# A recommendation tower on one core: shared squares and idle passes in the first group, the top's first layer among the last banks, dense rows in one pass

## The chip, the core and the metric

The kernel runs on one core of a Trainium2 chip. The metric is the device time of one execution in microseconds. Time before: median 926.73 us of three runs (924.47 to 926.83).

## What is computed

For each of 512 rows, 32 embedding vectors of 32 numbers are looked up. A two-layer interaction network (CIN) works on them, and a three-layer perceptron, the "top", on its sums and on 16 dense inputs:

```python
e = stack([tbl_f[ids[:, f]] for f in range(32)], axis=1)          # (512, 32, 32)
x0 = prev = e
for W in (filter_0, filter_1):                                    # 128 maps each
    z = einsum('bhd,bmd->bhmd', x0, prev).reshape(b, h * m, d)
    prev = relu(einsum('bpd,pn->bnd', z, W[0]))
    outs.append(prev)
z = sum(concatenate(outs, axis=1), axis=-1)                       # (512, 256)
h = relu(concatenate([z, dense_ctx], axis=1) @ W_top1 + b_top1)   # 272 -> 512
h = relu(h @ W_top2 + b_top2)                                     # 512 -> 256
y = h @ W_top3                                                    # 256 -> 1
```

## The kernel before, in words

The 512 rows are four tiles of 128, and the 32 positions `d` of a vector are taken four at a time: 32 groups, eight for each tile. fp32 products run as fp32r passes of TensorE (PE) on a high and a low part of each operand, so a product is three passes: high by high, high by low, low by high. The order of the work on each engine is written out by hand, as one program per engine; semaphores tie them together.

- **First layer of a group.** `make_tail`, `x_high_part`, `x_low_part`, `tail_high_part` and `tail_low_part` stage the group's embeddings and some products of them with their low parts. `turn` (L256) transposes them on PE into the bank `ps_u`, `evacuate` (L456) copies them to `xt` on ScalarE (ACT). `pair_sums` (L267) makes sums of pairs in four quarters `kq`; `square` (L460) squares each in its bank and copies it as a high part `z_hi`, `low_square` (L602) subtracts that on VectorE (DVE) for the low part `z_lo`. `tail_layer1` and `pairs_layer1` (L275, L280) multiply with the first filter into the bank `ps_c1`. `high_part` (L469) and `low_part` (L610) take the relu out of it as `c1_hi` and `c1_lo`, and `add_s1` sums it.
- **Second layer of a group.** A group has four chunks (one `d` each) of eight banks. Four banks of a chunk go to ScalarE (`act_bank`, ring of three banks), four to VectorE (`dve_bank`, ring of three), the latter two chunks behind (`BEHIND`). A bank is three passes of 512 columns (`products_bank`, L288). ScalarE scales its banks into `prod`, GpSimd (POOL) adds those up, and VectorE's `chunk_bank` (L657) adds its banks to the sum, four instructions a bank.
- **Steps.** A group is 16 steps `s` on each engine, and the tables `SUMS_AT`, `L1_AT` and `TURN_AT` (L40 to L42) say at which step the first layer of the next group, and the turn of the one after, are slipped in.
- **The opening.** The gathers of the first tile come one after the other on GpSimd. The preparation (filters split, dense rows turned by `transpose` at L383 after all seven loads of `mlp_in`) lies beside them. From the 28th gather on PE runs 16 warm-up passes (L392), whose results nobody reads. Then come the turn, the pair sums, the tail and, quarter by quarter, the first layer of group 0, and the turn of group 1.
- **The end.** In the last group the features of the first three tiles (`EARLY`, 384 columns) are turned and copied (`turn_features`, `copy_features`). After the last banks PE runs the top for them: `mlp_first` (four blocks of three fp32 products: the dense rows at L348, two halves of the features at L349 and L350), `mlp_second` (eight products), `mlp_third` (two). Then the same for the last tile (`LATE`, 128 columns), whose features need VectorE's `finish` and `fold_tile` first. ScalarE does the relus and copies.

Of the kernel before, what the change touches and what calls it, by code (L numbers as in the profile page):

```python
# [7 lines left out]
BATCH, FIELDS, DIM, MAPS = 512, 32, 32, 128  # L8
DENSE, HID1, HID2 = 16, 512, 256
P = 128  # L10
# [31 lines left out]
TURN_AT = 12  # L42
X_HIGH_AT, T_HIGH_AT, HIGH_AT = 0, 4, 13
# [5 lines left out]
WARM_UPS, WARM_AFTER = 16, 28  # L49
# [5 lines left out]
def mlp_part(tiles):  # L55
    return 0 if tiles == EARLY else 1

# [13 lines left out]
def cin_tower(nc, dense, ids, tables, w_top1, b_top1, w_top2, b_top2, w_top3, w0_a, w0_b, w1, out):  # L71
# [3 lines left out]
    with ExitStack() as ctx:  # L75
# [12 lines left out]
        z_lo = sb("z_lo", [P, Z_LO_RING, D_GROUP * P], f32r)  # L88

# [30 lines left out]
        wt1_d = sb("wt1_d", [DENSE, HID1])  # L120
# [5 lines left out]
        dense_t = sb("dense_t", [DENSE, BATCH])  # L126
# [26 lines left out]
        dense_turned, dense_ready = map(sem, ("dense_turned", "dense_ready"))  # L153
# [3 lines left out]
        W0_DMAS, MLP_DMAS = 4, 7  # L157
# [8 lines left out]
        def _(sp):  # L166
            sp.dma_start(ids_sb[:, :, :], ids.rearrange("(t p) f -> p t f", p=P)).then_inc(ids_in, 16)
            sp.dma_start(w1_raw[:, :, :], w1.rearrange("(h m) n -> m h n", m=MAPS)).then_inc(w1_in, 16)

            sp.dma_start(wt1[:, :, :], w_top1[0:2 * P, :].rearrange("(k p) n -> p k n", p=P)).then_inc(mlp_in, 16)  # L170
            sp.dma_start(wt1_d[:, :], w_top1[2 * P:2 * P + DENSE, :]).then_inc(mlp_in, 16)
# [7 lines left out]
            sp.dma_start(dense_sb[:, :, :], dense.rearrange("(t p) f -> p t f", p=P)).then_inc(mlp_in, 16)  # L179
# [75 lines left out]
        def _(pe):  # L255
# [24 lines left out]
            def pairs_layer1(n, kq):  # L280
                low = z_lo[:, (KQ * n + kq) % Z_LO_RING, :]
                pe.wait_ge(squared, 2 * (KQ * n + kq + 1))
# [27 lines left out]
            def group(g):  # L310
                pe.wait_ge(hi_ready, g + 1)
                for s in range(STEPS):
                    chunk, i = D_GROUP * g + s // STEPS_CHUNK, s % STEPS_CHUNK
                    act_bank(chunk, i)
                    if g + 1 < GROUPS:
                        if s in SUMS_AT:
                            pair_sums(g + 1, SUMS_AT[s])
                        if s in L1_AT:
                            if L1_AT[s] == 0:
                                tail_layer1(g + 1)  # L320
                            pairs_layer1(g + 1, L1_AT[s])
# [16 lines left out]
            def mlp_first(tiles, hidden):  # L338
                part, cols = mlp_part(tiles), slice(tiles.start * P, tiles.stop * P)
                n = cols.stop - cols.start  # L340
                pe.wait_ge(mlp_copied, part + 1)
                if part:
                    pe.wait_ge(stt_done, STT_CHUNK * CHUNKS)
                for m in range(HID1 // P):
                    if m == 2 and not part:
                        pe.wait_ge(products, STEPS * GROUPS)
                    maps, bank = slice(m * P, (m + 1) * P), hidden[m]
                    nc.tensor.matmul(bank[:, 0:n], wt1_d[:, maps], dense_t[:, cols], start=True, stop=False)  # L348
                    nc.tensor.matmul(bank[:, 0:n], wt1[:, 0, maps], f1[:, cols], start=False, stop=False)  # L349
                    nc.tensor.matmul(bank[:, 0:n], wt1[:, 1, maps], f2[:, cols], start=False, stop=True).then_inc(h1_full, 1)  # L350

            def mlp_second(tiles, hidden):
                part, cols = mlp_part(tiles), slice(tiles.start * P, tiles.stop * P)
                n = cols.stop - cols.start
                for m in range(HID2 // P):
                    for k in range(HID1 // P):
                        if m == 0:
                            pe.wait_ge(h1_ready, HID1 // P * part + max(k, 1) + 1)
                        last = nc.tensor.matmul(hidden[m][:, 0:n], wt2[:, k, m * P:(m + 1) * P], h1[:, k, cols],  # L359
                                                start=k == 0, stop=k == HID1 // P - 1)  # L360
                    last.then_inc(h2_full, 1)
# [19 lines left out]
            pe.wait_ge(mlp_in, 16 * MLP_DMAS)  # L381
            for t in range(TILES):
                last = nc.tensor.transpose(banks[3][0:DENSE, t * P:(t + 1) * P], dense_sb[:, t, :], ident[:, :])  # L383
# [360 lines left out]
```

## Time and profile before

| what | value |
|---|---|
| median of three runs | 926.73 us (924.47 to 926.83) |
| the profiled execution's own time | 926.38 us |
| its span, first to last instruction | 924.6 us |
| mean granted clock of PE | 0.998 |
| PE busy | 875.9 us (95%) |
| PE weight loads busy | 707.8 us (77%) |
| DVE busy | 755.5 us (82%) |
| ACT busy | 768.6 us (83%) |
| POOL busy | 737.5 us (80%) |

The span is what the trace shows; 1.8 us of the execution's time lie around it. Busy shares are means over the opening (gathers, until about 46 us), the 32 groups and the end, which have different limits. The granted clock is given as a share of 2.4 GHz: 1.00 is that, 0.50 is 1.2 GHz. Times in all views count from the start of the span.

### The profile page before, as it was taken

To read this page: it belongs to the slowest core of one execution; us is meant where nothing else is said; L and a number is where in the kernel's file an instruction comes from. 1 tells how busy PE (TensorE), PEld (TensorE's weight loads), DVE (VectorE), ACT (ScalarE), POOL (GpSimd) and SP (SyncE) were. 2 spreads that over 40 slices of the span, in tenths; PEclk is the share of its full clock that TensorE was granted. 3 is DMA by queue.
4 is the path that set the end of the run, shared out by engine and by line. 5 is a ranking of instruction groups with operands and counts; after the bars stand their busy time and mean duration, and the time that the engine had idled before them with its cause. 6 is when DMAs were issued, how large, how long until landed. Compare 5 with 4: busy or idle time off the path is not lost.

```text
span 924.6 us, 14304 instructions
## 1 busy us (share of the span) xinstructions
PE 875.9 (95%) x3868; PEld 707.8 (77%) x3868; DVE 755.5 (82%) x2366; ACT 768.6 (83%) x2460; POOL 737.5 (80%) x608
## 2 busy tenths in 40 slices
PE   1279999999999999999999999999999999999999
PEld 0157888888888788888888778888888878888865
DVE  4028888888888988888888988888888998888891
ACT  2179988998898889889988889899898888988852
POOL 6779888988888889888888888877777777777660
PEclk9999999999999999999999999999999999999999
DMA  6000000000000000000000000000000000000000
GB/s 177 13 11 3 4 3 4 4 4 3 4 3 4 2 4 4 4 3 4 2 4 4 3 4 3 4 3 1 2 1 0 1 1 1 1 0 1 1 1 0
DMA packets 9337, 6.87 MB, mean 7 GB/s; under 512 B 4279, under 2 KB 7959, under 8 KB 9256
## 3 DMA queue, kind: packets, MB, share of 16 engines
q0 software_dynamic: 4096, 2.11, 1.5%
q1 hardware_dynamic: 4002, 3.28, 1.3%
q8 instruction: 30, 0.49, 0.2%
q10 hardware_dynamic: 1158, 0.57, 0.2%
q14 instruction: 51, 0.42, 0.1%
HBM read 5.95 MB, written 0.00 MB: 6 GB/s over the span
## 4 chain that ended last, share of the span: by engine, by line
PE 87%; DVE 5%; POOL 3%; issue 2%; ACT 2%; DMA 1%; ACTq 0%
PE bank L292 24%; PE bank L296 23%; PE bank L293 23%; POOL sb_emb L188 3%; PE bank L272 3%; PE bank L286 3%; PE bank L283 3%; PE bank L284 3%; DVE sb_acc L676 3%; PE bank L264 1%; DVE sb_w0m L654 1%; ACT sb_prod L489 1%; PE bank L359 1%; PE bank L278 1%; PE bank L349 1%
## 5 line engine op out<-in xcount | busy, mean ns | idle before, releaser
L489 ACT ACTIVATE sb_prod<-bank,sb_emb 128x128 f32<-128x128 f32 x2048 | 576.6, 376 | 86.5 <-PE bank L296 84.2
L676 DVE SCALAR_TENSOR_TENSOR sb_acc<-bank,sb_emb,sb_acc 128x128 f32<-128x128 f32 x1792 | 502.4, 341 | 46.8 <-PE bank L296 46.5
L292 PE MATMUL bank<-sb_w_hi,sb_c_hi 128*128 128x512 f32 x1024 | 403.5, 394 | 2.6 <-DVE sb_acc L676 1.7
L296 PE MATMUL bank<-sb_w_hi,sb_c_lo 128*128 128x512 f32 x1024 | 399.6, 390 | 0.0
L293 PE MATMUL bank<-sb_w_lo,sb_c_hi 128*128 128x512 f32 x1024 | 399.4, 390 | 0.0
L197 POOL TENSOR_TENSOR sb_gpair<-sb_prod 128x1024 f32<-128x1024 f32 x128 | 307.5, 2402 | 109.8 <-ACT sb_prod L489 109.8
L292 PEld LDWEIGHTS bank<-sb_w_hi,sb_c_hi 128*128 128x128 f32 x1024 | 192.5, 188 | 46.4 <-DVE sb_acc L676 6.3
L296 PEld LDWEIGHTS bank<-sb_w_hi,sb_c_lo 128*128 128x128 f32 x1024 | 192.2, 188 | 41.7 <-DVE sb_c_lo L612 0.4
L293 PEld LDWEIGHTS bank<-sb_w_lo,sb_c_hi 128*128 128x128 f32 x1024 | 192.6, 188 | 39.5
L200 POOL TENSOR_TENSOR sb_gsum<-sb_gpair 128x512 f32<-128x512 f32 x128 | 175.8, 1374 | 10.0
L188 POOL DMA_INDIRECT sb_emb<-tbl,sb_ids x128 | 123.2, 962 | 28.2 <-issue 15.5
L607 DVE TENSOR_TENSOR sb_z_lo<-bank,sb_z_hi 128x512 fp32r<-128x512 f32 x128 | 88.3, 690 | 37.9 <-ACT sb_z_hi L467 37.0
L205 POOL TENSOR_TENSOR sb_gfold<-sb_gsum 128x256 f32<-128x256 f32 x128 | 94.8, 741 | 10.0
L676 DVE SCALAR_TENSOR_TENSOR sb_acc<-bank,sb_emb,sb_gfold 128x128 f32<-128x128 f32 x256 | 77.9, 345 | 23.1 <-PE bank L296 21.9
L463 ACT ACTIVATE bank<-bank 128x512 f32<-128x512 f32 x128 | 80.5, 629 | 0.6 <-PE bank L272 0.6
L467 ACT ACTIVATE sb_z_hi<-bank 128x512 fp32r<-128x512 f32 x128 | 76.6, 599 | 4.1
L272 PE MATMUL bank<-sb_xt,sb_pick 112*128 112x512 f32 x128 | 50.8, 401 | 4.2 <-DVE sb_z_lo L607 3.5
L286 PE MATMUL bank<-sb_z_lo,sb_w0q_hi 128*128 128x512 f32 x128 | 50.7, 396 | 1.8 <-DVE sb_z_lo L607 1.8
L283 PE MATMUL bank<-sb_z_hi,sb_w0q_hi 128*128 128x512 f32 x128 | 50.7, 396 | 0.4 <-ACT sb_z_hi L467 0.4
L284 PE MATMUL bank<-sb_z_hi,sb_w0q_lo 128*128 128x512 f32 x128 | 50.5, 394 | 0.0
L272 PEld LDWEIGHTS bank<-sb_xt,sb_pick 112*128 112x128 f32 x128 | 23.9, 188 | 11.6 <-DVE sb_z_lo L607 6.1
L286 PEld LDWEIGHTS bank<-sb_z_lo,sb_w0q_hi 128*128 128x128 f32 x128 | 24.4, 191 | 7.6 <-DVE sb_z_lo L607 2.3
(78 smaller groups left out, 396.6 us busy)
## 6 DMA issues: line engine op xcount, KB each, us to landing
sb_emb<-tbl,sb_ids POOLq DMA_INDIRECT x128, 2.4
sb_wt<-W_top SPq DMA_DIRECT2D x2, 512.0 KB
sb_w0m<-w_a ACTq DMA_DIRECT2D x1, 256.0 KB
sb_w0m_b<-w_b ACTq DMA_DIRECT2D x1, 256.0 KB
sb_ids<-ids SPq DMA_DIRECT2D x1, 64.0 KB, 3.0
sb_wt_d<-W_top SPq DMA_DIRECT2D x1, 32.0 KB
sb_dense<-dense_ctx SPq DMA_DIRECT2D x1, 32.0 KB
sb_w0t<-w_a ACTq DMA_DIRECT2D x1, 24.0 KB
```

Source lines behind the costliest of these rows:

```text
L188: nc.gpsimd.indirect_dma_start(out=emb[:, t, f, :], out_offset=None, in_=tables[f], in_offset=bass.IndirectOffsetOnAxis(ap=ids_sb[:, t, f: ...
L197: nc.gpsimd.tensor_tensor(out=gpair[:, :], in0=both[:, 0:2 * BANK], in1=both[:, 2 * BANK:4 * BANK], op=ALU.add).then_inc(sums, 1)
L200: nc.gpsimd.tensor_tensor(out=gsum[:, :], in0=gpair[:, 0:BANK], in1=gpair[:, BANK:2 * BANK], op=ALU.add).then_inc(sums, 1)
L205: nc.gpsimd.tensor_tensor(out=gfold[:, chunk % FOLD_RING, :], in0=gsum[:, 0:BANK // 2], in1=gsum[:, BANK // 2:BANK], op=ALU.add).then_inc( ...
L272: nc.tensor.matmul(sums_bank(n, kq)[:, :], pick[0:ROWS, kq, :], xt[0:ROWS, n % 2, :], start=True, stop=True).then_inc(summed, 1)
L286: nc.tensor.matmul(ps_c1[:, :], w0q_hi[:, kq, :], low, start=False, stop=kq == KQ - 1).then_inc(l1_steps, 1)
L292: nc.tensor.matmul(bank[:, :], hi, w1_hi[:, cols], start=True, stop=False)
L293: nc.tensor.matmul(bank[:, :], hi, w1_lo[:, cols], start=False, stop=False)
L296: nc.tensor.matmul(bank[:, :], lo, w1_hi[:, cols], start=False, stop=True).then_inc(full, 1)
L489: last_product = nc.scalar.activation(prod[:, k % PROD_RING, cols], bank[:, cols], ACT.Copy, scale=emb[:, t, h, d0 + c:d0 + c + 1])
L607: nc.vector.tensor_tensor(out=z_lo[:, k % Z_LO_RING, :], in0=bank[:, :], in1=z_hi[:, kq, :].bitcast(f32), op=ALU.subtract).then_inc(low_sq ...
L676: nc.vector.scalar_tensor_tensor(out=so_far, in0=bank[:, j * MAPS:(j + 1) * MAPS], scalar=emb[:, t, h, d:d + 1], in1=before, op0=ALU.mult, ...
```

## The change

- **Squares of group 0.** ScalarE squares quarters 0 to 2, VectorE quarter 3 (`SQUARED_BY_DVE`): it copies the bank to `gsum`, multiplies bank by copy into the bank and copies that to `z_hi`. All low parts of group 0 have a buffer of their own (`first_low`), and PE runs all high passes first (order 0, 3, 1, 2), then the low ones (3, 0, 1, 2).
- **Idle passes.** `keep_warm` runs passes whose results nobody reads, into `ps_dve[0]`: 18 instead of 16 at the start, 3 after the turn, 2 after the tail, 2 after the second quarter's high passes.
- **Group 1's staging.** Its high parts on ScalarE come after all squares, its low parts on VectorE after group 0's low part; turn and evacuation move into step 1 of group 0, and the sums and products of its first layer to the steps of `FIRST_SUMS_AT` and `FIRST_L1_AT`. The waits on `squared` count two less, as group 0 has one square fewer on ScalarE.
- **Dense rows in one pass.** The 16 rows of the dense inputs and of their weights are stored three times (high, low, high against high, high, low), so that one fp32r product of 48 rows takes the place of an fp32 one of 16. The splitting is done in the preparation; their two loads come right after the second filter's on SP's queue, and ScalarE waits for them first.
- **The top among the last banks.** After each second of the last eight VectorE banks PE runs one block of the early first layer. The late features are turned between the two halves of the early second layer, and the late first layer comes ahead of the early third.

```diff
+SQUARED_BY_DVE, FIRST_HIGHS, FIRST_LOWS = 3, (0, 3, 1, 2), (3, 0, 1, 2)
+FIRST_TURN_AT, FIRST_SUMS_AT, FIRST_L1_AT = 1, {2: 0, 4: 1, 6: 2, 9: 3}, {6: 0, 8: 1, 10: 2, 13: 3}
-WARM_UPS, WARM_AFTER = 16, 28
+WARM_UPS, WARM_AFTER = 18, 28
...
 # SP
+            sp.dma_start(dense_sb[:, :, :], dense.rearrange("(t p) f -> p t f", p=P)).then_inc(dense_in, 16)
+            repeated = bass.AP(w_top1.tensor, w_top1.offset + 2 * P * HID1, [[0, 3], [HID1, DENSE], [1, HID1]])
+            sp.dma_start(wt1_d[:, :], repeated).then_inc(dense_in, 16)
             sp.dma_start(wt1[:, :, :], ...)
...
 # PE, opening
+            keep_warm(WARM_UPS)
             turn(0)
+            keep_warm(3)
             for kq in range(KQ):
                 pair_sums(0, kq)
             tail_layer1(0)
-            for kq in range(KQ):
-                pairs_layer1(0, kq)
-            turn(1)
+            keep_warm(2)
+            for i, kq in enumerate(FIRST_HIGHS):
+                if kq == SQUARED_BY_DVE:
+                    pe.wait_ge(first_squared, 3)
+                else:
+                    pe.wait_ge(squared, 2 * (kq + 1))
+                nc.tensor.matmul(ps_c1[:, :], w0q_hi[:, kq, :], z_hi[:, kq, :], start=False, stop=False)
+                nc.tensor.matmul(ps_c1[:, :], w0q_lo[:, kq, :], z_hi[:, kq, :], start=False, stop=False)
+                if i == 1:
+                    keep_warm(2)
+            for i, kq in enumerate(FIRST_LOWS):
+                pe.wait_ge(low_squared, i + 1)
+                nc.tensor.matmul(ps_c1[:, :], w0q_hi[:, kq, :], first_low(kq), start=False,
+                                 stop=i == KQ - 1).then_inc(l1_steps, 1)
...
 # PE, end
             for chunk in range(CHUNKS - BEHIND, CHUNKS):
                 for i in range(STEPS_CHUNK):
                     dve_bank(chunk, i)
-            mlp_first(EARLY, banks[0:4])
-            mlp_second(EARLY, banks[0:4])
+                    if i % 2 == 1:
+                        mlp_first(EARLY, banks[0:4], 2 * (chunk - CHUNKS + BEHIND) + i // 2)
+
+            mlp_second(EARLY, banks[0:4], 0)
             turn_features(LATE, banks[3])
+            mlp_second(EARLY, banks[0:4], 1)
+            for m in range(HID1 // P):
+                mlp_first(LATE, banks[4:8], m)
             mlp_third(EARLY, banks[2])
...
 # ACT
+            act.wait_ge(dense_in, 16 * DENSE_DMAS)
...
-            for kq in range(KQ):
+            for kq in range(SQUARED_BY_DVE):
                 square(0, kq)
-                if kq == 1:
-                    x_high_part(1)
-                    tail_high_part(1)
+            x_high_part(1)
+            tail_high_part(1)
             high_part(0)
-            evacuate(1)
...
 # DVE
+            for kq in FIRST_LOWS:
+                if kq == SQUARED_BY_DVE:
+                    bank = sums_bank(0, kq)
+                    dve.wait_ge(summed, kq + 1)
+                    nc.vector.tensor_copy(gsum[:, :], bank[:, :]).then_inc(first_squared, 1)
+                    dve.wait_ge(first_squared, 1)
+                    nc.vector.tensor_tensor(out=bank[:, :], in0=bank[:, :], in1=gsum[:, :], op=ALU.mult).then_inc(first_squared, 1)
+                    dve.wait_ge(first_squared, 2)
+                    nc.vector.tensor_copy(z_hi[:, kq, :], bank[:, :]).then_inc(first_squared, 1)
+                    dve.wait_ge(first_squared, 3)
+                else:
+                    dve.wait_ge(squared, 2 * (kq + 1))
+                first_low_square(kq)
+            low_part(0)
             x_low_part(1)
             tail_low_part(1)
-            for kq in range(KQ):
-                low_square(0, kq)
-            low_part(0)
             add_s1(0)
```

Three places show what moves. The first is PE in the opening, from the warm-ups to the first layer of group 0 (`sb_w_hi` with `sb_ident_r` is a warm-up or idle pass, `sb_pick` the pair sums, `sb_z_hi` and `sb_z_lo` the quarters). Before:

```order
L392 MATMUL bank<-sb_w_hi,sb_ident_r 128x512 x16
L264 MATMUL bank<-sb_ident_r,sb_xn 112x128 x4
L272 MATMUL bank<-sb_xt,sb_pick 128x512 x4
L278 MATMUL bank<-sb_xt,sb_w0t_r 128x512
L283 MATMUL bank<-sb_z_hi,sb_w0q_hi 128x512
L284 MATMUL bank<-sb_z_hi,sb_w0q_lo 128x512
L286 MATMUL bank<-sb_z_lo,sb_w0q_hi 128x512
```

The last three stand there four times, and then the turn of group 1 and the first bank. Of the change, up to the first bank's first pass, with the repeated high passes left out:

```order
L422 MATMUL bank<-sb_w_hi,sb_ident_r 128x512 x18
L288 MATMUL bank<-sb_ident_r,sb_xn 112x128 x4
L422 MATMUL bank<-sb_w_hi,sb_ident_r 128x512 x3
L296 MATMUL bank<-sb_xt,sb_pick 128x512 x4
L302 MATMUL bank<-sb_xt,sb_w0t_r 128x512
L422 MATMUL bank<-sb_w_hi,sb_ident_r 128x512 x2
L436 MATMUL bank<-sb_z_hi,sb_w0q_hi 128x512
L437 MATMUL bank<-sb_z_hi,sb_w0q_lo 128x512
...
L442 MATMUL bank<-sb_z_lo_first,sb_w0q_hi 128x512
L442 MATMUL bank<-sb_z_lo,sb_w0q_hi 128x512 x2
L442 MATMUL bank<-sb_z_lo_first,sb_w0q_hi 128x512
L316 MATMUL bank<-sb_w_hi,sb_c_hi 128x512
```

The high passes of all quarters (with two idle passes after the second pair) now stand ahead of all low ones, and no turn stands ahead of the first bank.

The second is VectorE in the opening, after the tails of group 1 (`sb_tail_raw`). Before:

```order
L588 TENSOR_TENSOR sb_tail_raw<-sb_emb 128x64
L593 TENSOR_TENSOR sb_xn<-sb_emb,sb_xn 128x4x32
L598 TENSOR_TENSOR sb_xn<-sb_tail_raw,sb_xn 128x4x16
L607 TENSOR_TENSOR sb_z_lo<-bank,sb_z_hi 128x512 x4
L612 SCALAR_TENSOR_TENSOR sb_c_lo<-bank,sb_c_hi 128x512
```

Of the change:

```order
L649 TENSOR_TENSOR sb_tail_raw<-sb_emb 128x64
L772 COPY sb_gsum<-bank 128x512
L774 TENSOR_TENSOR bank<-bank,sb_gsum 128x512
L776 CAST sb_z_hi<-bank 128x512
L761 TENSOR_TENSOR sb_z_lo_first<-bank,sb_z_hi 128x512
L761 TENSOR_TENSOR sb_z_lo<-bank,sb_z_hi 128x512 x2
L761 TENSOR_TENSOR sb_z_lo_first<-bank,sb_z_hi 128x512
L673 SCALAR_TENSOR_TENSOR sb_c_lo<-bank,sb_c_hi 128x512
L654 TENSOR_TENSOR sb_xn<-sb_emb,sb_xn 128x4x32
L659 TENSOR_TENSOR sb_xn<-sb_tail_raw,sb_xn 128x4x16
```

Three operations of the square are new, and group 1's low parts stand behind `c1_lo` of group 0.

The third is PE at the end of the last banks. Of the change, from the last bank but one to the late first layer's first block:

```order
L316 MATMUL bank<-sb_w_hi,sb_c_hi 128x512
L317 MATMUL bank<-sb_w_lo,sb_c_hi 128x512
L320 MATMUL bank<-sb_w_hi,sb_c_lo 128x512
L376 MATMUL bank<-sb_dense_t,sb_wt_d_r 128x384
L377 MATMUL bank<-sb_f,sb_wt 128x384
L378 MATMUL bank<-sb_f,sb_wt 128x384
L386 MATMUL bank<-sb_w_raw,sb_wt 128x384 x4
L361 MATMUL bank<-sb_ident,sb_w0m 128x128
L386 MATMUL bank<-sb_w_raw,sb_wt 128x384 x4
L376 MATMUL bank<-sb_dense_t,sb_wt_d_r 128x128
L377 MATMUL bank<-sb_f,sb_wt 128x128
L378 MATMUL bank<-sb_f,sb_wt 128x128
```

Three more such blocks of 384 columns stand between the pairs of banks ahead of this; before, all four came after the last bank, the second layer was one run of eight, and the third layer stood between it and the late first layer.

## Rows read from the trace of the kernel before

**Rows 1.** Windows of stretches in groups 0 and 1: us, busy us by engine (instructions), PEclk, DMA

```profile
60.00:63.00 3.00, 2.13 (x9) 1.21 (x8) 0.69 (x1) 2.97 (x12) 1.52 (x3) 1.00 0.07 11
70.50:75.00 4.50, 4.50 (x20) 3.73 (x21) 3.14 (x11) 4.47 (x16) 4.04 (x3) 1.00 0.03 4
83.40:109.50 26.10, 26.10 (x119) 21.51 (x118) 22.64 (x73) 23.43 (x78) 23.18 (x20) 1.00 0.02 4
```

**Rows 2.** Timeline of PE, opening: start, us, engine, line, shapes, [idle before <-releaser]

```profile
40.98 5.94 PE L392 MATMUL bank<-sb_w_hi,sb_ident_r 128*128 128x512 f32 x16 [21.11 <-DMA sb_emb<-tbl,sb_ids]
...
48.28 1.19 PE L272 MATMUL bank<-sb_xt,sb_pick 112*128 112x512 f32 x4 [0.69 <-ACT sb_xt L458]
...
52.64 0.80 PE L286 MATMUL bank<-sb_z_lo,sb_w0q_hi 128*128 128x512 f32 x1 [1.83 <-DVE sb_z_lo L607]
...
53.66 0.63 PE L284 MATMUL bank<-sb_z_hi,sb_w0q_lo 128*128 128x512 f32 x1
54.08 0.63 PE L286 MATMUL bank<-sb_z_lo,sb_w0q_hi 128*128 128x512 f32 x1
```

**Rows 3.** Windows, the same columns: the granted clock in the opening

```profile
52.20:52.40 0.20, 0.00 (x0) 0.00 (x0) 0.20 (x1) 0.20 (x1) 0.20 (x1) 0.50 0.00 0
```

**Rows 4.** Timeline of DVE, opening: work on whole banks

```profile
51.90 1.28 DVE L607 TENSOR_TENSOR sb_z_lo<-bank,sb_z_hi 128x512 fp32r<-128x512 f32 x2
...
57.83 0.68 DVE L620 TENSOR_SCALAR sb_s<-bank 128x512 f32<-128x512 f32 x1
```

**Rows 5.** Timeline of ACT, opening and group 0

```profile
50.54 0.60 ACT L467 ACTIVATE sb_z_hi<-bank 128x512 fp32r<-128x512 f32 x1
...
56.59 0.60 ACT L471 ACTIVATE sb_c_hi<-bank 128x512 fp32r<-128x512 f32 x1 [2.71 <-PE bank L286]
57.08 0.59 ACT L458 ACTIVATE sb_xt<-bank 112x512 fp32r<-112x512 f32 x1
58.51 1.14 ACT L489 ACTIVATE sb_prod<-bank,sb_emb 128x128 f32<-128x128 f32 x4 [0.83 <-PE bank L296]
...
76.87 0.62 ACT L458 ACTIVATE sb_xt<-bank 112x512 fp32r<-112x512 f32 x1
```

**Rows 6.** Timeline of PE: the first DVE bank of chunk 126

```profile
891.96 0.39 PE L292 MATMUL bank<-sb_w_hi,sb_c_hi 128*128 128x512 f32 x1
892.18 0.39 PE L293 MATMUL bank<-sb_w_lo,sb_c_hi 128*128 128x512 f32 x1
```

**Rows 7.** Chain that ended last, after the last bank: start, us, engine, line, count

```profile
899.81 0.84 PE bank L348 x2
...
909.11 5.16 PE bank L359 x16
...
914.38 1.38 PE bank L368 x4
915.76 0.41 PE bank L348 x2
...
919.98 1.85 PE bank L359 x16
```

**Rows 8.** Timeline of DVE after its last bank

```profile
901.92 0.69 DVE L630 TENSOR_TENSOR sb_c<-sb_acc 128x512 f32<-128x512 f32 x1
...
903.83 0.29 DVE L654 TENSOR_TENSOR sb_w0m<-sb_s_half 128x128 f32<-128x128 f32 x1
```

**Rows 9.** Timeline of ACT in the top

```profile
914.31 0.58 ACT L527 ACTIVATE sb_w_raw<-bank,sb_bt 128x384 f32<-128x384 f32 x1 [2.00 <-PE bank L359]
...
921.86 0.37 ACT L527 ACTIVATE sb_w_raw<-bank,sb_bt 128x128 f32<-128x128 f32 x1 [0.53 <-PE bank L359]
```

**Rows 10.** Timelines of PE and ACT before the first group: preparation

```profile
18.84 1.02 PE L383 MATMUL bank<-sb_ident,sb_dense 128*16 128x128 f32 x4 [0.52 <-DMA sb_dense<-dense_ctx]
...
14.77 1.64 ACT L428 ACTIVATE bank<-sb_w_raw 128x512 fp32r<-128x512 f32 x3 [9.22 <-DMA sb_w_raw<-w]
...
26.89 0.57 ACT L431 ACTIVATE sb_dense_t<-bank 16x512 f32<-16x512 f32 x1
```

More of the change, by code:

```diff
@@ L56, in mlp_part, with sums_at, l1_at @@
     return 0 if tiles == EARLY else 1
+def sums_at(g):
+    return SUMS_AT if g else FIRST_SUMS_AT
+def l1_at(g):
+    return L1_AT if g else FIRST_L1_AT
 def gathers_at(g, c):
@@ L314, in group @@
                     act_bank(chunk, i)
+                    if g == 0 and s == FIRST_TURN_AT:
+                        turn(1)
                     if g + 1 < GROUPS:
[L316 to L319, printed above, removed]
+                        if s in sums_at(g):
+                            pair_sums(g + 1, sums_at(g)[s])
+                        if s in l1_at(g):
+                            if l1_at(g)[s] == 0:
                                 tail_layer1(g + 1)
-                            pairs_layer1(g + 1, L1_AT[s])
+                            pairs_layer1(g + 1, l1_at(g)[s])
                     if g + 2 < GROUPS and s == TURN_AT:
@@ L336, in turn_features, with mlp_first @@
                 last.then_inc(mlp_turned, 1)
-            def mlp_first(tiles, hidden):
+            def mlp_first(tiles, hidden, m):
                 part, cols = mlp_part(tiles), slice(tiles.start * P, tiles.stop * P)
                 n = cols.stop - cols.start
[L341 to L350, printed above, removed]
@@ L352, in mlp_second @@
-            def mlp_second(tiles, hidden):
+                if m == 0:
+                    pe.wait_ge(mlp_copied, part + 1)
+                    if part:
+                        pe.wait_ge(stt_done, STT_CHUNK * CHUNKS)
+                    else:
+                        pe.wait_ge(mlp_in, 16 * MLP_DMAS)
+                if m == 2 and not part:
+                    pe.wait_ge(products, STEPS * GROUPS)
+                maps, bank = slice(m * P, (m + 1) * P), hidden[m]
+                nc.tensor.matmul(bank[:, 0:n], wt1_d_r[:, maps], dense_t[:, cols], start=True, stop=False)
@@ L353, in mlp_second @@
+                nc.tensor.matmul(bank[:, 0:n], wt1[:, 0, maps], f1[:, cols], start=False, stop=False)
+                nc.tensor.matmul(bank[:, 0:n], wt1[:, 1, maps], f2[:, cols], start=False, stop=True).then_inc(h1_full, 1)
+            def mlp_second(tiles, hidden, m):
                 part, cols = mlp_part(tiles), slice(tiles.start * P, tiles.stop * P)
                 n = cols.stop - cols.start
[L355 to L361, printed above, removed]
+                for k in range(HID1 // P):
+                    if m == 0:
+                        pe.wait_ge(h1_ready, HID1 // P * part + max(k, 1) + 1)
+                    last = nc.tensor.matmul(hidden[m][:, 0:n], wt2[:, k, m * P:(m + 1) * P], h1[:, k, cols],
+                                            start=k == 0, stop=k == HID1 // P - 1)
+                last.then_inc(h2_full, 1)
@@ L380, in _ @@
             last.then_inc(diag_summed, 1)
[L381 removed]
+            pe.wait_ge(dense_staged, 1)
             for t in range(TILES):
[L383 removed]
+                last = nc.tensor.transpose(banks[3][0:DENSE_ROWS, t * P:(t + 1) * P].bitcast(f32r), dense_n[:, t, :], ident_r[:, :])
             last.then_inc(dense_turned, 1)
@@ L390, in _, with keep_warm @@
             pe.wait_ge(most_gathered, 16 * WARM_AFTER)
-            for _ in range(WARM_UPS):
-                nc.tensor.matmul(ps_c1[:, :], ident_r[:, :], w1_hi[:, 0:BANK], start=True, stop=True)
+            def keep_warm(passes):
+                for _ in range(passes):
+                    nc.tensor.matmul(ps_dve[0][:, :], ident_r[:, :], w1_hi[:, 0:BANK], start=True, stop=True)
+            keep_warm(WARM_UPS)
             turn(0)
+            keep_warm(3)
             for kq in range(KQ):
@@ L492, in group @@
                     if g + 1 < GROUPS:
-                        if s in SUMS_AT:
-                            square(g + 1, SUMS_AT[s])
+                        if s in sums_at(g):
+                            square(g + 1, sums_at(g)[s])
                         if s == HIGH_AT:
                             high_part(g + 1)
+                    if g == 0 and s == FIRST_TURN_AT:
+                        evacuate(1)
                     if g + 2 < GROUPS:
```

52 lines of the change are left out of this document (38 added, 14 removed).

## The prediction

> **What bounds the kernel now.** I read the windows first: through a middle group PE is busy for all of its 26.10 us [rows 1]. The work there isn't touched, so time can only be won before PE runs dense and after its last bank. In group 0 PE is busy 2.13 of 3 us while ScalarE is busy 2.97, and from 70.5 on PE is full again [rows 1]: whatever delays ScalarE at the start of group 0 delays everything behind it.
>
> The timeline of the opening shows how group 0 comes to start. Four pair sums end at 49.47 (48.28 + 1.19); then PE stands idle 1.83 us for VectorE's first low part and only starts at 52.64 [rows 2]. In that wait the granted clock falls from 1.00 to 0.50, that is from 2.4 to 1.2 GHz [rows 3], and the next passes start 0.42 us apart (53.66 to 54.08) [rows 2], where a pass in the full-clock stretch takes 0.22 (891.96 to 892.18) [rows 6]. ScalarE gets the finished layer at 56.59 and begins products at 58.51 [rows 5].
>
> The chain behind the last bank shows the other end: twelve fp32 products of the top's first layer alone, 899.81 to 909.11, then the second layer (5.16), the third (1.38) and the same again for the last tile [rows 7]. Before that, in the last eight VectorE banks, PE keeps waiting for a ring slot: it starts them at 891.96 [rows 6] and is done at 899.81, 7.85 us for 8 x 3 x 0.22 = 5.3 us of passes.
>
> **The preparation costs nothing as long as its cover holds.** ScalarE now waits for the dense rows before it does anything else. In the trace the dense rows, last of seven loads, were there by 18.84; ScalarE's splitting of the second filter ran from 14.77 to 27.46 [rows 10]. Moved back to start at 18.84 it ends at 31.5; VectorE's four new small operations, each below the 0.68 of a whole bank [rows 4], bring 34.3 at most. The first warm-up waits for a gather until 40.98 [rows 2]: 6.7 us spare. From there on delay would count one for one. The dense loads move ahead of the top's weights on SP's queue; those are wanted only in the top.
>
> **The opening's chain, 1.8 us shorter.** Two more warm-up passes end 0.44 later at 0.22 each, of which the turn's own wait takes part: 0.2 (between 0 and 0.84 at the low clock). So VectorE gets its sum at 49.67. Its row of work is a copy out of the bank, a product, a copy to the high part and four low parts. Low parts take 0.64 each (1.28 for two), a single-input operation from a bank 0.68 [rows 4]. No row shows VectorE writing into a bank it reads; nearest is the 0.64 to 0.69 of those rows, not below 0.5 and hardly above twice. 3 x 0.68 + 4 x 0.64 + four hand-overs of about 0.03 are 4.7: 54.4. PE's last low pass, 0.4 long, ends at 54.8, where before ScalarE took over at 56.59. ScalarE isn't late for it: its second square is split by 51.14 (50.54 + 0.60) [rows 5], the third a pair later, near 52.5, and VectorE wants it at 53.8. PE's eight high passes and four idle ones fit into the time from the sums at 49.7 on, provided they run at 0.22. Staging of group 1 on VectorE, which stood between, comes later under PE's first banks.
>
> **What it gives back, 0.6 us.** Turn and evacuation of group 1 move from the gap before the first product into step 1. The evacuation ran at 57.08, in ScalarE's wait for its first product at 58.51: free [rows 5]. It now lies among ScalarE's products, where ScalarE is the bound: 0.62, as the same operation takes at 76.87 [rows 5]. PE has room for the turn there. The sums of group 1 come at steps 2, 4, 6, 9 instead of 0, 3, 6, 9, the last two where they were. The opening so wins 1.2, kept because PE is dense from 70.5 on (now 69.3). Ends: minus 0.6, if VectorE's three new operations cost twice, and plus 1.8.
>
> **The idle passes.** What a row shows: after 1.83 us of idle, on top of shorter waits, the clock had fallen [rows 2, 3]. Now the longest wait is some 1.1 us (PE waits from about 50.6 for VectorE's square at 51.7) with two passes on its far side. I take it that the clock stays.
>
> **The top, 3.6 us shorter.** One first-layer map block costs (909.11 - 899.81) / 4 = 2.33, of which the dense pass is 0.84 [rows 7]. As one pass of 384 columns it takes three quarters of 0.22, 0.17, and something for changing between the two kinds of pass: 0.25. No row shows that mix; the ends are 0.17 and the old 0.84. A block is then 1.74. Four blocks and eight banks (0.66 each) are 12.2 us of PE without a wait, since the ring is no longer ahead of VectorE: 891.96 to 904.2. VectorE trailed PE by 2.1 at the end (901.92 against 899.81) and can't trail more now; its four closing operations take 2.2 (901.92 to 904.12) [rows 8], so its features are there by about 906.8. PE does the first half of the second layer (2.58) meanwhile, to 906.8, then the turn, 0.11 (909.11 + 5.16 to 914.38), and the other half: 909.5.
>
> Here a new wait begins. ScalarE has still the relu (0.58) and the copy of the late features to do, the latter no longer than a relu of 128 columns (0.37) [rows 9]; before, PE's third layer of 1.38 lay over that. So the late first layer starts at 910.5. Its blocks cost (919.98 - 915.76) / 4 = 1.06 with 0.41 for the dense pass [rows 7]; at 0.15 a block is 0.8, four are 3.2: 913.7. The third layer of the early tiles: 915.1. ScalarE copies that result first (at most 0.58) and then does two relus (0.37 and some 0.27 more) before PE may begin the late second layer: about 916.3, another wait of some 1.1. With 1.85 for it: 918.2, where before it ended at 921.83. That is 3.6; with the dense passes no cheaper than now it is 0.2, at their lowest 4.1.
>
> **Sum.** 1.2 + 3.6 = 4.8. The profiled execution took 926.38, 0.35 below the median of the runs shown: 926.4 - 4.8 = **921.6 us**.
>
> **Rivals.**
> A. The clock falls in the opening all the same. For it: the new waits come where it fell before. Against: five more passes sit between the warm-ups and the fall's place, and the waits are shorter. From 51.7 PE then has twelve passes at 0.42, 5.0, to 56.7; the opening loses 0.1 and the evacuation 0.6: 926.4 - 3.6 + 0.7 = 923.5.
> The Trainium skill, "TensorE: Matmul & The Clock Gate", section "A second HAM failure mode: psum-queue depth-cycling", tells of a kernel whose TensorE idles briefly and often between groups of matmuls and so swings between both clocks, losing throughput. By that rule it would be this rival's time; the trace agrees as to the one fall in rows 3, and not in group 0, where PE works 2.13 of 3 us at 1.00 in rows 1.
>
> B. The opening's gain is lost in group 0. PE's first sum of group 1 waits in step 2 for the evacuation of step 1; if ScalarE finds its sums late by 0.4 at steps 2, 4 and 6, 1.2 is gone: 922.8. Against it: PE is ahead of ScalarE by up to three banks there.
>
> C. Slower. The clock falls in the top's two new waits (0.95 and 1.1 us, from 909.5). Behind them lie 3.2 + 1.4 + 1.85 + 0.4, some 6.9 us of passes; at half speed that is up to 6.9 more: 928.5. It turns to a loss once over 4.8 us of them run slow. For it: rows 3. Against: between both waits PE works 4.6 us, and no wait reaches 1.83.
>
> **Chances.** Forecast 0.70, A 0.18, B 0.08, C 0.04. About 0.3% (2.8 us) is what a measurement of this kernel can tell from no change, so the line is at 923.6 to 923.9: the forecast is faster but for 0.04 (a dense pass near its old cost), B nearly whole, A half: faster 0.80, same 0.17, slower 0.03. The range runs from 920.3 (dense passes at their lowest, a full 1.8 in the opening) to 924.3 (A with a dearer dense pass).
>
> **What would show it.** Right: first product on ScalarE near 56.8; PEclk 1.00 through the opening; PE free of waits from its first bank of chunk 126 to the features' copy, then two waits of about 1 us; one dense pass near 0.25. Wrong: PEclk 0.50 before the first bank or in the top; VectorE's product into its bank above 1 us; a dense pass that still costs 0.8; ScalarE waiting in steps 2 to 6 of group 0; a warm-up later than 41.0.

## The result, and the profile after

The changed kernel took **923.83 us** (median of 12 runs, 923.50 to 924.62) beside 926.37 for the kernel before on the same chip (12 runs, 924.47 to 926.83): a ratio of **0.9977**, 95% interval 0.9968 to 0.9986. The interval lies below 1, so it is faster, by 2.5 us where 4.8 were forecast; profiled execution against profiled execution (924.25 and 926.38) by 2.1. The kernel before has two levels: over all comparisons 56 of its 94 runs lie near 926.3 (median 926.34, mean granted clock 0.998 nearly throughout) and 38 near 924.7 (median 924.74, mostly 1.000), and the profile ahead of the prediction is one of the upper level. The change's 12 runs all have 1.000.

The timeline of TensorE in the opening of the change (start, us, engine, line, shapes, idle before it and what ended it):

```profile
40.90 6.83 PE L422 MATMUL bank<-sb_w_hi,sb_ident_r 128*128 128x512 f32 x18 [18.63 <-DMA sb_emb<-tbl,sb_ids]
47.57 0.44 PE L288 MATMUL bank<-sb_ident_r,sb_xn 128*112 128x128 f32 x4
...
48.70 1.19 PE L296 MATMUL bank<-sb_xt,sb_pick 112*128 112x512 f32 x4
...
52.13 0.50 PE L436 MATMUL bank<-sb_z_hi,sb_w0q_hi 128*128 128x512 f32 x1 [0.90 <-DVE sb_z_hi L776]
...
55.85 0.50 PE L316 MATMUL bank<-sb_w_hi,sb_c_hi 128*128 128x512 f32 x1 [0.69 <-ACT sb_c_hi L523]
```

The 1.83 us wait of [rows 2] has become 0.90, and a pass behind it takes 0.50 where one took 0.80. The windows there (the columns of [rows 1]) show the clock at 1.00, against 0.50 in [rows 3]:

```profile
52.00:53.00 1.00, 0.87 (x4) 0.73 (x5) 0.97 (x3) 0.97 (x4) 0.88 (x1) 1.00 0.12 16
54.00:56.00 2.00, 1.31 (x7) 0.76 (x6) 0.77 (x2) 0.60 (x1) 1.39 (x3) 1.00 0.06 8
```

ScalarE takes over the finished first layer (`c1_hi`) at 55.20, 1.39 before [rows 5], and begins products at 57.12 instead of 58.51:

```profile
55.20 0.60 ACT L523 ACTIVATE sb_c_hi<-bank 128x512 fp32r<-128x512 f32 x1 [2.00 <-PE bank L442]
57.12 1.14 ACT L541 ACTIVATE sb_prod<-bank,sb_emb 128x128 f32<-128x128 f32 x4 [1.32 <-PE bank L320]
...
59.46 0.65 ACT L510 ACTIVATE sb_xt<-bank 112x512 fp32r<-112x512 f32 x1
```

But group 0 gives it all back. TensorE at the four sums of group 1, at the first pass of group 1's first layer (L302) and at the first VectorE bank of chunk 126:

```profile
60.15 0.50 PE L296 MATMUL bank<-sb_xt,sb_pick 112*128 112x512 f32 x1 [1.32 <-ACT sb_xt L510]
63.03 0.50 PE L296 MATMUL bank<-sb_xt,sb_pick 112*128 112x512 f32 x1 [0.99 <-DVE sb_z_lo L668]
66.20 0.50 PE L296 MATMUL bank<-sb_xt,sb_pick 112*128 112x512 f32 x1 [1.28 <-DVE sb_z_lo L668]
66.54 0.40 PE L302 MATMUL bank<-sb_xt,sb_w0t_r 112*128 112x512 f32 x1
...
70.87 0.40 PE L296 MATMUL bank<-sb_xt,sb_pick 112*128 112x512 f32 x1
...
892.20 0.39 PE L316 MATMUL bank<-sb_w_hi,sb_c_hi 128*128 128x512 f32 x1
```

The same sums, and that pass (L278), in the kernel before:

```profile
58.31 0.40 PE L272 MATMUL bank<-sb_xt,sb_pick 112*128 112x512 f32 x1
61.54 0.49 PE L272 MATMUL bank<-sb_xt,sb_pick 112*128 112x512 f32 x1 [0.75 <-DVE sb_z_lo L607]
...
62.96 0.39 PE L278 MATMUL bank<-sb_xt,sb_w0t_r 112*128 112x512 f32 x1
...
66.06 0.51 PE L272 MATMUL bank<-sb_xt,sb_pick 112*128 112x512 f32 x1 [0.66 <-DVE sb_z_lo L607]
70.47 0.50 PE L272 MATMUL bank<-sb_xt,sb_pick 112*128 112x512 f32 x1 [0.41 <-DVE sb_z_lo L607]
```

TensorE waits 3.59 us there now and 1.82 before: 1.77 us more, while the fourth sum goes from 11.96 us after the first product (70.47 - 58.51) to 13.75 (70.87 - 57.12), 1.79 more. From the third sum on TensorE runs dense, and the first bank of chunk 126 starts at 892.20, 0.24 *later* than in [rows 6].

So the whole gain comes from the top. The chain that ended last, in the change (start, us, engine, tile, line):

```profile
893.87 0.37 PE bank L376
894.24 0.84 PE bank L377 x2
895.08 0.65 PE bank L378 x2
...
905.44 2.58 PE bank L386 x8
908.13 2.60 PE bank L386 x8
910.75 0.58 ACT sb_w_raw L579
911.55 0.32 PE bank L376
911.87 0.42 PE bank L377 x2
912.51 0.25 PE bank L376
...
915.20 1.40 PE bank L395 x4
916.62 0.48 ACT sb_y L583
917.10 0.51 ACT sb_w_raw L576 x2
917.65 2.07 PE bank L386 x16
...
920.57 0.27 ACT sb_y L583
```

Against [rows 7]: a dense pass of 384 columns takes 0.37 instead of 0.84, one of 128 columns 0.25 instead of 0.41. The timeline lists no wait of TensorE from 892.20 to the end of the early second layer at 910.73, and then two, up to 911.55 and 917.65, which it gives as 0.84 for the features' copy and 1.07 for ScalarE's relus. The last copy starts at 920.57, 28.37 after the first bank of chunk 126, where before it was 30.73 (922.69 by that chain, from 891.96): 2.36 shorter.

### The profile page after: what moved, and what is told of

Read it like the earlier page. It is cut to its first block, busy times and chain, and to the rows that moved or that the text cites. A ratio compares the mean times of both kernels' runs of the same rounds, so it can differ in the third digit from the quotient of the medians.

```text
span 922.4 us, 14311 instructions
## 1 busy us (share of the span) xinstructions
PE 872.2 (95%) x3869; PEld 708.4 (77%) x3869; DVE 759.8 (82%) x2373; ACT 767.4 (83%) x2459; POOL 737.5 (80%) x608
## 4 chain that ended last, share of the span: by engine, by line
PE 89%; DVE 4%; POOL 3%; issue 2%; ACT 1%; DMA 1%
PE bank L316 24%; PE bank L320 24%; PE bank L317 24%; PE bank L296 3%; PE bank L307 3%; PE bank L308 3%; PE bank L310 3%; POOL sb_emb L212 3%; DVE sb_acc L737 2%; PE bank L422 1%; PE bank L288 1%; PE bank L386 1%; PE bank L302 1%; DVE sb_w0m L715 1%; PE bank L377 1%
## 5 line engine op out<-in xcount | busy, mean ns | idle before, releaser
L668 DVE TENSOR_TENSOR sb_z_lo<-bank,sb_z_hi 128x512 fp32r<-128x512 f32 x124 | 85.7, 691 | 35.7 <-ACT sb_z_hi L519 35.7
L307 PE MATMUL bank<-sb_z_hi,sb_w0q_hi 128*128 128x512 f32 x124 | 48.5, 392 | 0.0
L308 PE MATMUL bank<-sb_z_hi,sb_w0q_lo 128*128 128x512 f32 x124 | 48.4, 391 | 0.0
L310 PE MATMUL bank<-sb_z_lo,sb_w0q_hi 128*128 128x512 f32 x124 | 48.4, 390 | 0.0
L308 PEld LDWEIGHTS bank<-sb_z_hi,sb_w0q_lo 128*128 128x128 f32 x124 | 23.4, 189 | 5.0
```

What stands on the lines that cost most here:

```text
L308: nc.tensor.matmul(ps_c1[:, :], w0q_lo[:, kq, :], z_hi[:, kq, :], start=False, stop=False)
L668: nc.vector.tensor_tensor(out=z_lo[:, k % Z_LO_RING, :], in0=bank[:, :], in1=z_hi[:, kq, :].bitcast(f32), op=ALU.subtract).then_inc(low_sq ...
```

## Experiments

Every kernel was timed against the kernel before in five rounds. "Clock" is the mean granted clock of a run; 1.000 is a run without a fall. Ratios are to the kernel before, with a 95% interval. Differences between kernels below are between medians, at clock 1.000 where that is said.

### Where the kernel before has its two levels from

**Six idle passes in the old wait**, in the kernel before, after the second pass of `pairs_layer1`:

```diff
+IDLE = 6
...
+                if n == 0 and kq == 0:
+                    for _ in range(IDLE):
+                        nc.tensor.matmul(ps_dve[0][:, :], ident_r[:, :], w1_hi[:, 0:BANK], start=True, stop=True)
                 pe.wait_ge(low_squared, KQ * n + kq + 1)
```

> The kernel before with one thing added: six passes whose result is not used, put on TensorE after the second sum pass of the first bank in the first group, where the trace of before waits 1.83 us. Theory (the upper of before's two levels, 926.4, is the clock falling in that wait, the lower, 924.6, is the same work without the fall): every run at the lower level, 924.3 to 925.1, mean granted clock 1.000, ratio to before near 0.998. Rival (the two levels come from somewhere else, the wait in the opening does not decide them): still two levels, median near 926.4. Second rival (the six passes themselves delay the sums): all runs at 925.2 to 926.

924.77 us (11 runs, 924.30 to 925.42), ratio 0.9989 (0.9980 to 0.9998): only the lower level is left (ten runs have clock 1.000; one has 0.989, at 924.74, and is no slower). TensorE's timeline:

```profile
49.84 1.55 PE L288 MATMUL bank<-sb_w_hi,sb_ident_r 128*128 128x512 f32 x6
51.87 0.50 PE L290 MATMUL bank<-sb_z_lo,sb_w0q_hi 128*128 128x512 f32 x1 [0.48 <-DVE sb_z_lo L611]
...
55.15 0.50 PE L296 MATMUL bank<-sb_w_hi,sb_c_hi 128*128 128x512 f32 x1 [0.42 <-ACT sb_c_hi L475]
```

The wait is 0.48, and the first bank starts at 55.15 with the *old* chain, against 55.85 in the change. Starts counted from the span's start mislead here, though, as the warm-ups do not end at the same time: the turn starts at 46.28 in this execution and at 47.57 in the change's. From the start of the pair sums to `c1_hi` the chain takes 8.31 us in the kernel before (48.28 to 56.59), 7.02 with these idle passes (47.48 to 54.50) and 6.50 in the change (48.70 to 55.20). So of the 1.8 us that the prediction had booked for a shorter chain, 1.3 are the clock and 0.5 the shared squares.

**Without the idle passes**, in the change: `keep_warm(3)` and both `keep_warm(2)` removed, 16 warm-ups. **16 warm-ups**, in the change: `WARM_UPS = 16` alone.

> The change without its seven idle passes between the opening's steps, and with 16 warm-ups instead of 18: squares still shared, dense rows in one pass, the top's new order. Theory (idle passes, not the shorter chain, keep the clock): the clock falls in most runs between 50 and 55 us, mean granted clock 0.998 there, and these runs take 925.0 to 925.8, the others 923.4 to 924. Rival (the shorter chain leaves no wait long enough, the idle passes do nothing): all runs at 923.2 to 924.2 with 1.000.

> The change with 16 warm-ups instead of 18 and nothing else. Theory (the two warm-ups cost little, since group 0 is what loses the opening's gain): 923.5 to 924.1, as the change. Rival (they hold the turn, 47.57 against operands staged at 46.7, and all that follows it): 922.9 to 923.3.

Without idle passes: 924.40 us (11 runs, 923.39 to 925.51), seven at clock 1.000 and four at 0.998 (925.13 to 925.51). The four are where the theory had the fallen runs, but it expected most runs there and the fall in the opening: in the profiled execution (925.27) the opening keeps 1.00 without idle passes, and the fall is in the top. Its windows (columns as above):

```profile
54.00:55.00 1.00, 0.50 (x1) 0.19 (x1) 0.04 (x1) 0.36 (x1) 0.70 (x2) 1.00 0.16 16
...
913.00:915.00 2.00, 2.00 (x9) 1.61 (x9) 0.00 (x0) 0.00 (x0) 0.00 (x0) 0.58 0.00 0
```

With 16 warm-ups: 923.87 us (11 runs, 923.41 to 925.65), the eight at 1.000 at 923.41 to 924.30 and three at 0.998 at 925.2 and above. At 1.000 the median is 923.47, 0.36 below the change, so the two warm-ups cost about what was forecast (0.2, between 0 and 0.84); in the best version below taking them out gains nothing. So the idle passes suffice against the fall in the opening. That the shorter chain suffices as well is not shown by one execution that kept its clock, as one with the old chain kept it, too (below); where the falls of the unprofiled runs lie is not known.

### What the opening lost

**The turn back**: turn and evacuation of group 1 ahead of group 0 again, its low parts on VectorE just ahead of group 0's low part, its sums and products at the old steps; the shared squares and the idle passes stay.

```diff
-FIRST_TURN_AT, FIRST_SUMS_AT, FIRST_L1_AT = 1, {2: 0, 4: 1, 6: 2, 9: 3}, {6: 0, 8: 1, 10: 2, 13: 3}
+FIRST_TURN_AT, FIRST_SUMS_AT, FIRST_L1_AT = -1, SUMS_AT, L1_AT
...
+            turn(1)
             for g in range(GROUPS):
...
+            evacuate(1)
...
-            low_part(0)
             x_low_part(1)
             tail_low_part(1)
+            low_part(0)
```

> The change with turn and evacuation of group 1 ahead of group 0 again, in the wait for the first high part (its low parts on VectorE just ahead of group 0's low part), and the old steps for sums and products of group 1. Theory 1 (the steps of group 0 are where the opening's gain is lost: PE waits 1.32, 0.99 and 1.28 us in them, and then has five passes more to do in the stretch where it is dense): 1.2 to 1.8 us faster than the change, 922.0 to 922.6, PE waits in group 0 below 1.8 us. Theory 2 (ScalarE's own work bounds group 0 whatever the order): 0.6 at most, 923.2 or above.

922.46 us (6 runs, 921.56 to 923.55), ratio 0.9969 (0.9957 to 0.9981); the four at clock 1.000 have a median of 922.12, 1.7 below the change. The waits at the sums of group 1 are the old ones again:

```profile
59.28 0.50 PE L296 MATMUL bank<-sb_xt,sb_pick 112*128 112x512 f32 x1 [0.78 <-DVE sb_z_lo L670]
63.80 0.50 PE L296 MATMUL bank<-sb_xt,sb_pick 112*128 112x512 f32 x1 [0.66 <-DVE sb_z_lo L670]
68.22 0.50 PE L296 MATMUL bank<-sb_xt,sb_pick 112*128 112x512 f32 x1 [0.41 <-DVE sb_z_lo L670]
```

1.85 us in all, and 68.22 is 11.98 after the first product, which starts at 56.24 here. That settles group 0: the move of the turn, with its staging and the steps behind it, cost the 1.8. Which of the three had what share no run shows.

**The old opening**, whole, with the rest of the change: 16 warm-ups, four squares on ScalarE, quarter by quarter, no idle passes. **With idle passes**: the same with the six of the first experiment, and with ScalarE's order of the last experiment on the top, below.

> The change with the old opening (16 warm-ups, no idle passes, ScalarE squaring all four quarters, turn and evacuation of group 1 ahead of group 0, the old steps); the top and the dense rows as in the change. Theory 1 (the top alone brings the gain, 2.4 us from PE's first bank of chunk 126 on, and the new opening loses in group 0 what it wins ahead of it): 924.0 where the clock falls in the opening as in the kernel before, 922.2 in runs where it doesn't, so no slower than the change. Theory 2 (the opening brings 1.2 as I predicted and the top only the rest): 925.0 or more.

> The old opening whole (ScalarE squares all four quarters, high and low passes quarter by quarter, 16 warm-ups) with 6 idle passes in PE's wait for the first low part, and the top with relu_order's order. Theory 1 (the shared squares bring under 0.5 us, and what the new opening saves is the fall of the clock): 919.9 to 920.5, near both, no run with a fallen clock. Rival (sharing the squares shortens the chain by the 1.8 us I predicted): 921.3 or above.

The old opening: 923.93 us (12 runs, 922.08 to 928.04). Three runs at 1.000 took 922.08 to 922.43, so without a fall the old opening is 1.65 *better* than the new one (923.83 - 922.18). Its profiled execution waits the same 1.83 us and yet keeps its clock there (the pass after it takes 0.50), and falls later, in the top. So it shows the old chain without a fall, in TensorE's and ScalarE's timelines:

```profile
48.14 1.19 PE L296 MATMUL bank<-sb_xt,sb_pick 112*128 112x512 f32 x4 [0.69 <-ACT sb_xt L498]
...
55.12 0.60 ACT L511 ACTIVATE sb_c_hi<-bank 128x512 fp32r<-128x512 f32 x1 [1.37 <-PE bank L310]
```

That is 6.98 us, where the change takes 6.50: again 0.5 for the shared squares. With idle passes: 920.65 us (5 runs, 920.22 to 920.93), a little above what I expected, all at 1.000, 0.55 above the best version below, which has the shared squares and the turn back. With both at 16 warm-ups the difference is 0.42 (920.23, below). So much the shared squares bring, with the idle passes placed otherwise, in keeping with the 0.5 of the chain. The 1.65 is then mainly 1.7 for group 0 and 0.4 for the warm-ups, less 0.5 for the squares.

### The top

**The dense pass alone**: of the whole change only the dense rows in one pass; opening and order of the top as before. **Old order of the top**: the change with the last 20 lines of TensorE's program as before.

```diff
-                    if i % 2 == 1:
-                        mlp_first(EARLY, banks[0:4], 2 * (chunk - CHUNKS + BEHIND) + i // 2)
...
+            for m in range(HID1 // P):
+                mlp_first(EARLY, banks[0:4], m)
...
```

**fp32 dense rows**: the change with this one product in fp32 again. It multiplies 16 rows of the high part only, so it leaves out the low part of the dense inputs; its cost is what is read here.

```diff
-                nc.tensor.matmul(bank[:, 0:n], wt1_d_r[:, maps], dense_t[:, cols], start=True, stop=False)
+                nc.tensor.matmul(bank[:, 0:n], wt1_d[0:DENSE, maps], dense_t[0:DENSE, cols].bitcast(f32), start=True, stop=False)
```

> The kernel before with the dense rows in one pass and nothing else of the change: old opening, old order of the top. Theory (the dense pass carries the change's whole gain, the new order of the top gives nothing net and the new opening takes some back): runs with mean granted clock 1.000 at 921.8 to 922.6, those with the fall at 923.5 to 924.4, both 2.2 to 2.6 below the level of the runs before at the same clock. Rival (the new order of the top carries part of it, as the prediction has it with about half of 3.6): 923.0 to 923.6 at 1.000, 924.7 to 925.3 with the fall.

> The change with the top in the old order behind the last bank (dense rows in one pass kept, opening kept). Theory 1 (the dense pass brings about 4 x 0.47 + 4 x 0.16 = 2.5, and the interleaving wins 2.1 that its two new waits of 0.84 and 1.07 give back): 923.7 to 924.0, no different from the change. Theory 2 (the interleaving carries the gain as predicted): 2 to 3 us slower than the change, 926.

> The change with the dense rows as an fp32 product of 16 rows again (of the high part only, so the split's low part of the dense inputs is left out); preparation and order as in the change. Theory 1 (the dense pass is the gain of the top: 0.84 instead of 0.37 four times, 0.41 instead of 0.26 four times, all of it on PE's path): 2.3 to 2.7 slower than the change, 926.1 to 926.5. Rival (the early blocks lie in PE's waits among the last banks and cost nothing there): 0.6 slower, 924.4.

The dense pass alone: 923.78 us (10 runs), **ratio 0.9978 (0.9968 to 0.9987), as much as the whole change**. Nine runs at 0.998 (in the profiled one the fall is in the opening) have a median of 923.79, 2.56 below the runs of the kernel before at 0.998 beside them (926.35); the one without took 922.17. The old order of the top: 923.82 us (11 runs, 923.26 to 924.45), the change's time to 0.01, so the interleaving brings nothing net. All eleven have clock 1.000. fp32 dense rows: 930.32 us (12 runs), slower than before, ratio 1.0032 (1.0019 to 1.0046). Five runs at 1.000 took 926.41 to 927.21, the lowest of them as expected and their median 2.8 above the change, and seven at 0.994 took 930.26 to 931.36. The windows of one of the seven (columns as above):

```profile
913.00:915.00 2.00, 1.97 (x12) 1.61 (x12) 0.00 (x0) 0.00 (x0) 0.00 (x0) 1.00 0.00 0
915.00:917.00 2.00, 2.00 (x10) 1.53 (x9) 0.00 (x0) 0.00 (x0) 0.00 (x0) 0.68 0.00 0
917.00:919.00 2.00, 2.00 (x7) 1.09 (x7) 0.00 (x0) 0.00 (x0) 0.00 (x0) 0.50 0.00 0
...
923.00:925.00 2.00, 2.00 (x12) 2.00 (x11) 0.00 (x0) 0.37 (x1) 0.00 (x0) 0.50 0.00 0
```

From about 915.6 on, in the middle of work behind the first new wait, the clock falls to 0.50 and stays there through the second wait. Between the medians of the two kinds of run 3.9 us are lost (930.57 and 926.63). This is rival C, in a kernel that has the change's two waits at the same size.

**ScalarE's order**: the copy of the late features ahead of the second of the early `mlp_second` relus, and the late `mlp_first` relus ahead of the copy of the early result.

```diff
+            second_relu(EARLY, banks[0:4], 0)
+            copy_features(LATE, banks[3])
+            second_relu(EARLY, banks[0:4], 1)
+            for m in range(HID1 // P):
+                first_relu(LATE, banks[4:8], m)
+            copy_result(EARLY, banks[0:4])
...
```

> The change with another order on ScalarE in the top: the late features are copied ahead of the last early relu, and the late first layer's relus come ahead of the copy of the early result. Theory 1 (two waits of 0.84 and 1.07 eat what the interleaving wins): both go, 1.6 to 1.9 us faster than the change, 921.9 to 922.2. Theory 2 (PE's weight loads or VectorE's features come next and hold PE): below 0.8.

921.56 us (5 runs, 921.39 to 922.27), ratio 0.9960 (0.9947 to 0.9973), all at 1.000. In the chain both waits are gone, the late first layer (L376) following the early second (L386), and the late second following the early third (L395):

```profile
907.47 2.58 PE bank L386 x8
910.05 0.25 PE bank L376
...
913.64 1.38 PE bank L395 x4
915.02 2.00 PE bank L386 x16
```

That is 2.27 less than the change, for two waits of together 1.91.

### Both repairs together

The turn back and ScalarE's order in one kernel; and the same with 16 warm-ups.

> turn_back and relu_order together. Theory 1 (two separate losses, one in group 0, one in the top's two waits): they add up, 1.5 to 1.9 us below relu_order's 921.6, so 919.7 to 920.1; the clock falls neither in the opening nor in the top in any run. Rival (in turn_back the profiled execution fell to 1.2 GHz in the top for a reason that lies in the opening): runs with the lower mean clock remain and the median stays above 920.8.

> both with 16 warm-ups ahead of the turn instead of 18. Theory 1 (the two passes hold up the turn, which was staged 0.8 us before the last warm-up ended): 0.3 to 0.8 faster than both, 919.1 to 919.6. Rival (the two passes keep the clock up later): no faster, and runs in which the clock falls in the opening, 1 to 2 us longer.

**920.10 us** (5 runs, 919.93 to 920.45), ratio 0.9938 (0.9925 to 0.9951): the best version, 3.7 below the change, where the repairs apart gave 1.7 and 2.3. With 16 warm-ups 920.23 (919.95 to 920.56): no gain, my expectation missed; the turn then waits 0.52 for its operands. None of the 15 runs of these two and of the idle passes in the old opening, nor of the five of ScalarE's order alone, has a clock under 1.000. All 20 are without the two new waits of the top, as are the eleven of the old order; every profiled execution that falls in the top has them.

## Why the prediction was off

The range held the time and the sign was right, but the gain was forecast at 4.8 and is 2.1 between the profiled executions. Three terms failed: the opening's chain, which was credited with what was the clock's; what the opening gives back; and the size of the dense pass.

- **The preparation costs nothing.** As forecast; the first warm-up starts at 40.90.
- **"The opening's chain, 1.8 us shorter."** The hand-over came 1.39 earlier: the chain from the sums on is 1.81 shorter, the sums start 0.42 later. VectorE's seven operations came within 0.1 of the estimate. But the step failed in what it credited: it compared with a profile in which the clock had fallen. Against the old chain without the fall (6.98 us) the new one (6.50) wins 0.5, about what the two warm-ups cost. The rest was the clock's, worth 1.6 between the two levels, and it is had only in the runs that would have fallen. (The low end of this term, with VectorE's three operations at twice their cost, adds up to minus 0.84 and not minus 0.6, and the low end of the range to 920.5 and not 920.3; nothing hangs on either.)
- **"What it gives back, 0.6 us."** This step failed most: it is 1.8. I counted what the evacuation adds to ScalarE, the engine that is bound there, and took TensorE to have room. TensorE's waits grew by 1.77. As the rows read, its first sum now waits for the evacuation (1.32), and its first layer of group 1, moved two steps back, no longer fills the slack of steps 0 to 6: it starts at 66.54, where it started at 62.96, in the stretch where TensorE is full. "Kept because PE is dense from 70.5 on" was the wrong way about: dense from 66.2 on, it can't make up what it left undone. Rival B named this place and the wait for the evacuation, with a price of 1.2 on top of the 0.6 and a chance of 0.08. Its further step, ScalarE finding its sums late, did not come: ScalarE's timeline lists no wait from its first product at 57.12 until 70.87.
- **The idle passes.** The clock stayed at 1.00 in all 12 runs, as forecast; rival A did not happen. The reason was only half right: two profiled executions without them keep the clock in the opening, one with the shorter chain and one with the old. What the idle passes are shown to do is take away the fall in the old wait (11 and 5 runs).
- **The dense pass** was mis-sized: 0.37 and 0.25 where 0.25 and 0.15 were taken. By four blocks of each that is 4 x 0.12 + 4 x 0.10 = 0.9 of the 1.2 us by which the top fell short of 3.6. The eight banks were mis-sized, too: from 892.20 to 905.44, less four blocks of 1.86, they take 5.8 instead of 5.3, 0.5 more. The pass is worth 4 x 0.47 + 4 x 0.16 = 2.5, as the kernel with it alone shows.
- **The two new waits** of 0.95 and 1.1 came as 0.84 and 1.07, 0.1 less in all. They eat what the interleaving wins, as forecast (0.2 net; measured 0.0).
- **Rival C** did not happen in the change's 12 runs. But of the relatives with the same two waits 7 of 12 runs (fp32 dense rows), 4 of 11 (no idle passes), 3 of 11 (16 warm-ups), 2 of 6 (the turn back) and 9 of 12 (the old opening, which has the 1.83 us wait as well) have a clock under 1.000. The four profiled executions among them that show a fall have it in the late first layer, behind the first wait. So 0.04 was too low, and that the change's 12 runs escaped may be luck: no run shows what kept their clock.

Put together at the levels measured: 926.34, less 2.56 for the dense pass, less 1.60 for the clock, plus 1.65 for the rest of the new opening, and 0.0 for the new order of the top, is 923.8.

## What to carry to other kernels

Before crediting a shorter chain, look whether the clock had fallen in the profile that it is compared with, and in how many runs: a few passes that nobody reads, put into the wait, may buy most of it. Compare the chain from its own first step, not from the start of the span. Work that fills the slack of one stage is not free to move, even where another engine is the bound: what an engine leaves undone in its slack it must do in the next stretch, and if it is full there, the time grows by that. When work is pulled forward on one engine, reorder its consumers too; here another order of a few lines on ScalarE gave nearly as much as the largest part of the change.

## What was not expected of the hardware

- **The same wait lets the clock fall in some runs and not in others.** After 1.83 us of idle before the first low pass it fell in the kernel with the dense pass alone (the pass after it 0.80 long, `c1_hi` at 56.85), and not in the old opening with the rest of the change (0.50, 55.12). In the top with the fp32 dense rows it fell behind a wait of 0.84, while TensorE was at work (windows above). The Trainium skill, "TensorE: Matmul & The Clock Gate", section "A second HAM failure mode: psum-queue depth-cycling", tells of a clock that swings because TensorE idles briefly and often between groups of matmuls; the trace agrees as to a fall behind a short wait, at 0.50 from 917 to 925, and not as to often, as there are two such waits here. Why the change with 18 warm-ups fell in none of 12 runs and with 16 in three of 11 stays open: no run shows what decides it.
- **The warm-ups do not take the same time twice.** In the profiled executions with 18 of them they take from 6.11 us (the turn back) to 6.86 (the old order of the top), 6.83 in the change, and the whole opening moves with their end. At 0.23 a pass they would take 4.1. The windows nevertheless give the clock as 1.00 from 41 to 48 in the change, so there the distance of the passes is the safer witness.
- **An fp32r pass ahead of fp32 products is dearer than its columns.** The rows of TensorE's weight loads in the change:

```profile
893.80 0.18 PEld L376 LDWEIGHTS bank<-sb_dense_t,sb_wt_d_r 48*128 48x128 f32 x1 [0.37 <-issue]
894.17 0.30 PEld L377 LDWEIGHTS bank<-sb_f,sb_wt 128*128 128x128 f32 x2 [0.18 <-issue]
...
895.57 0.19 PEld L317 LDWEIGHTS bank<-sb_w_lo,sb_c_hi 128*128 128x128 f32 x1
895.80 0.19 PEld L320 LDWEIGHTS bank<-sb_w_hi,sb_c_lo 128*128 128x128 f32 x1
```

The load for the dense rows starts 0.37 behind its predecessor's end, and the next product's 0.37 after its own start, with 0.18 of nothing between them; loads of like passes follow 0.23 apart (895.57, 895.80), each under the matmul before. So here load and pass seem to add up: 0.37 for 384 columns, where a pass of 512 columns among its like takes 0.23. The load itself is 182 ns (mean) for 48 rows as it was 183 for 16. The Trainium skill, the same page, section "LDWEIGHTS (loading the stationary operand)", says that the number of columns sets this time and not the rows. The trace agrees as to the rows. As to the size, the page's formula would give an estimate of 107 ns for 128 columns; the trace shows 182, and the measurement stands.
